# Layer 0's decay in PSUM, layer 1's projection in the prologue, a one-hot selector with step zero, and layer 1's softplus spread over the scan loop

## The diff under test

Five things. (1) Layer 0's decay is written to two PSUM banks instead of SBUF and read there by the scan; B has one bank, y one, and dBu has four buffers for both layers. (2) The taps of layer 1's convolution come as one row, are spread by TensorE and multiplied by VectorE, where a table of 128 rows was loaded and multiplied by GpSimd; half of in_proj1 goes ahead of the first scan. (3) The selector of 768 KB becomes a one-hot of 96x32, whose column is read with step zero over 128 columns; loads are reordered, and the Hadamard matrix comes apart from the packed inputs. (4) Layer 1's softplus is spread over ScalarE's and GpSimd's loop, and its last two operations go to VectorE behind the second norm. (5) The bias of both softplus inputs is added by TensorE, the first norm goes from VectorE to ScalarE, and the gating product to GpSimd.

```diff
+NB = 4
+        B0, Y0, DA0 = 0, 4, (1, 6)
-        sel = sb("sel", [3 * BC, BC, P], BF16)
+        onehot = sb("onehot", [3 * BC, BC], BF16)
-        dBu = sb("dBu", [P, 2, NH, L])
+        dBu = sb("dBu", [P, NB, NH, L])
+        def pickrow(n):
+            return onehot[:, n:n + 1].broadcast_to([3 * BC, P])
...
 # loads
-            sp.dma_start(pb2[:], a["pb2"]).then_inc(sm("ld_b2"), 16)
-            sp.dma_start(taps1, a["taps1"]).then_inc(sm("ld_taps1"), 16)
-            sp.dma_start(sel[:], a["sel"]).then_inc(sm("ld_sel"), 16)
+            for i in range(3):
+                sp.dma_start(onehot[i * BC:(i + 1) * BC], a["identb"][0:BC, 0:BC]).then_inc(sm("ld_sel"), 16)
+            sp.dma_start(taprow.rearrange("p (c d) -> p c d", c=DC + 1), a["taps1"][0:1]).then_inc(sm("ld_taps1"), 16)
+            sp.dma_start(pb2[:], a["pb2"][:, 0:PB2A]).then_inc(sm("ld_b2"), 16)
+            sp.dma_start(hadw[:], a["pb2"][:, PB2A:]).then_inc(sm("ld_had"), 16)
...
 # GpSimd, bmul
-                if n >= 2:
-                    pool.wait_ge(sm("scan_done"), n - 1)
-                pool.tensor_tensor(dBu[:, k % 2], du[ly], Bs[...], ALU.mult)
+                if n >= NB:
+                    pool.wait_ge(sm("scan_done"), n - NB + 1)
+                pool.tensor_tensor(dBu[:, n % NB], du[ly], Bs[...], ALU.mult)
...
-            pool.tensor_tensor(taps1[:, 0:DC], taps1[:, 0:DC], inw[1].unsqueeze(1).broadcast_to([P, DC, DI]), ALU.mult)
             for k in range(1, DS):
                 bmul(0, k)
+                if k in (11, 13, 14):
+                    log1p_rest1((11, 13, 14).index(k))
+            pool.wait_ge(sm("zt_ready"), 1)
+            pool.tensor_tensor(xn[:], zt[:], xn[:], ALU.mult).then_inc(sm("sz0_ready"), 1)
-            # here: the subtractions and sums of layer 1's softplus, delta[1] and du[1]
...
 # ScalarE, exp_dA
+                if ly == 0 and k >= 2:
+                    act_e.wait_ge(sm("scan_done"), k - 1)
+                if ly == 1:
                     act_e.wait_ge(sm("scan_done"), n - 2)
                 for h in range(NH):
-                    ins = A(dA[:, n % 3, h, 1:], delta[ly][:, h, 1:], ACT.Exp, scale=Aneg[:, ly, h, k:k + 1])
+                    to = PS[:, DA0[k % 2], h * L + 1:(h + 1) * L] if ly == 0 else dA[:, n % 3, h, 1:]
+                    ins = A(to, delta[ly][:, h, 1:], ACT.Exp, scale=Aneg[:, ly, h, k:k + 1])
...
 # ScalarE, in layer 0's loop
             for k in range(DS):
                 if k + 2 < DS:
                     exp_dA(0, k + 2)
                 if k % 2 == 1 and k // 2 + 2 < NPAIR:
                     copy_B0(k // 2 + 2)
+                if k == 0:
+                    conv_tanh(1)
                 if k == 2:
+                    # the first norm: xn = rstd * x + nmr, two operations
                 if k == 3:
                     # zt = tanh(xn / 2) + 1
+                if k == 4:
                     take_proj(1)
+                if k == 6:
+                    softplus_abs(1)
+                if k == 8:
+                    softplus_rest1()
+                if k == 9:
+                    # y1 and the mask of u1
+                if k == 10:
+                    # eye2
+            act_e.wait_ge(sm("rest1_ready"), 1)
+            softplus_ln(1)
...
 # TensorE
+            def dt_bias(ly):
+                for h in range(NH):
+                    pe.matmul(PS[:, dt_bank[ly], h * L:(h + 1) * L], ident, chan[:, ly, h, cb_dt:cb_dt + 1].broadcast_to([P, L]),
+                              start=(h == 0), stop=False, skip_group_check=True)
-                if m >= 2:
-                    pe.wait_ge(sm("Bs_ready"), m - 1)
+                if m >= 1:
+                    pe.wait_ge(sm("Bs_ready"), m)
                 for i in range(2):
-                    ins = pe.matmul(PS[:, m % 2, i * L:(i + 1) * L], sel[:, 2 * m + i, :], CS[0][:], start=True, stop=True)
+                    ins = pe.matmul(PS[:, B0, i * L:(i + 1) * L], pickrow(2 * m + i), CS[0][:], start=True, stop=True)
...
+            spread_taps()
             x_proj(0)
+            pe.wait_ge(sm("ld_b2"), 16)
+            dt_bias(0)
             dt_proj(0)
             spread_B0(0)
-            spread_B0(1)
             spread_C0(0)
+            in_proj1(0)
             # D * u is added to y
+            spread_B0(1)
             spread_C0(1)
-            in_proj1()
+            in_proj1(1)
             for k in range(DS + 2):
-                if k == 0:
+                if k == 3:
                     x_proj(1)
+                if k == 5:
+                    dt_bias(1)
                 if k == 6:
                     dt_proj(1)
...
 # VectorE
+            def make_taps(i):
+                v.tensor_tensor(taps1[:, 2 * i:2 * i + 2], bank(in_bank[1][i]).rearrange("p (c d) -> p c d", c=2),
+                                inw[1].unsqueeze(1).broadcast_to([P, 2, DI]), ALU.mult).then_inc(sm("taps1_ready"), 1)
...
+                decay = PS[:, DA0[k % 2], :] if ly == 0 else dA[:, n % 3].rearrange("p h t -> p (h t)")
-                v.tensor_tensor_scan(hs[...], dA[:, n % 3], dBu[:, k % 2], 0.0, ALU.mult, ALU.add)
+                v.tensor_tensor_scan(hs[...], decay, dBu[:, n % NB], 0.0, ALU.mult, ALU.add)
...
             for k in range(DS + 1):
                 if k < DS:
                     scan(0, k)
                 if k >= 1:
                     cmul0(k - 1)
-                if k == 0:
+                if k == 1:
                     make_u(1)
-            v.scalar_tensor_tensor(out=xn[:], in0=zt[:], scalar=1.0, in1=xn[:], op0=ALU.add, op1=ALU.mult)
...
             # second norm
+            v.tensor_tensor(delta[1], s_ln, s_relu, ALU.add).then_inc(sm("delta_ready1"), 1)
+            v.tensor_tensor(du[1], delta[1], us[1], ALU.mult).then_inc(sm("du_ready1"), 1)
```

More of the change, by code:

```diff
@@ L64 @@
 PB2 = {"ctx1": LP, "inT1": DI, "xp1": NH * XP, "gateT": KD * E, "ident": P, "had": KD * D}
+PB2A = sum(PB2.values()) - KD * D
 def view(tile, widths, name):
@@ L108, in flamingo_gated_block @@
         ident = view(pb2, PB2, "ident")
-        had = view(pb2, PB2, "had").rearrange("p (k f) -> p k f", k=KD)
+        hadw = sb("hadw", [P, KD * D])
+        had = hadw[:].rearrange("p (k f) -> p k f", k=KD)
         ones = sb("ones", [P, P])
@@ L116, in flamingo_gated_block @@
         Aneg = sb("Aneg", [P, 2, NH, DS])
+        nmr = sb("nmr", [P, NT])
         gates = sb("gates", [P, 4])
@@ L136, in flamingo_gated_block @@
         dA = sb("dA", [P, 3, NH, L])
+        zero = sb("zero", [P, NH, 1])
         BCs = sb("BCs", [P, 2, 2 * L + 2 * OWN])
@@ L161, in flamingo_gated_block @@
         combB = work[:, 3].rearrange("p (i t) -> p i t", i=2)
-        taps1 = sb("taps1", [P, DC + 1, DI])[:]
+        taprow = sb("taprow", [1, DC + 1, DI])[:].rearrange("p c d -> p (c d)")
+        taps1 = sb("taps1", [P, DC, DI])
         stage = [sb(f"stage{i}", [P, FW])[:] for i in range(2)]
@@ L188, in flamingo_gated_block, with z_of @@
         qhT = dBu[:, 1].rearrange("p h t -> p (h t)").bitcast(BF16).rearrange("p (k t) -> p k t", k=HB)
+        def pickrow(n):
+            return onehot[:, n:n + 1].broadcast_to([3 * BC, P])
+        def z_of(ly):
+            return PS[:, dt_bank[ly], :].rearrange("p (h t) -> p h t", h=NH)
         S = {}
@@ L251, in _ @@
             pool.memset(nhalf[:], -0.5)
+            pool.memset(zero[:], 0.0).then_inc(sm("zero_ready"), 1)
             pool.memset(rnd[:], ROUND)
@@ L267, in bmul @@
                 pool.wait_ge(sm("Bs_ready"), NPAIR * ly + m + 1)
-                if n >= 2:
-                    pool.wait_ge(sm("scan_done"), n - 1)
-                pool.tensor_tensor(dBu[:, k % 2], du[ly], Bs[:, m % 2, k % 2:k % 2 + 1, :].broadcast_to([P, NH, L]),
+                if n >= NB:
+                    pool.wait_ge(sm("scan_done"), n - NB + 1)
+                pool.tensor_tensor(dBu[:, n % NB], du[ly], Bs[:, m % 2, k % 2:k % 2 + 1, :].broadcast_to([P, NH, L]),
                                    ALU.mult).then_inc(sm("bmul_done"), 1)
@@ L280, in _, with log1p_rest1 @@
             inverse_root(1)
[L282 to L285, removed]
+            def log1p_rest1(part):
+                if part == 0:
+                    pool.wait_ge(sm("plus1_ready"), 1)
+                    plus1 = s_ln.rearrange("p h t -> p (h t)").rearrange("p (k t) -> p k t", t=P)
+                    link(pool.tensor_tensor(plus1, plus1, ones[:].unsqueeze(1).broadcast_to([P, NH * L // P, P]), ALU.subtract))
+                if part == 1:
+                    link(pool.tensor_tensor(s_abs, s_exp, s_ln, ALU.subtract))
+                if part == 2:
+                    pool.wait_ge(sm("relu_ready1"), 1)
+                    pool.tensor_tensor(s_relu, s_abs, s_relu, ALU.add).then_inc(sm("rest1_ready"), 1)
             pool.wait_ge(sm("du_ready0"), 1)
@@ L363, in take_proj, with softplus_abs, softplus_rest1, softplus_ln @@
                 A(CS[ly][:], PS[0:3 * BC, xp_bank[ly], 0:L], ACT.Copy).then_inc(sm(f"bc1_ready{ly}"), 1)
```

(101 more changed lines are left out.)

44 lines of the change are left out of this document (16 added, 28 removed).

## What the kernel has to compute

```python
def xattn(ctx, z, ...):                       # once for each layer
    x = in_proj(ctx);  u = silu(causal_conv4(x) + conv_b)
    dt_lo, Bm, Cm = split(x_proj(u))
    delta = softplus(dt_proj(dt_lo) + dt_b)   # 256 channels x 256 steps of time
    A = -exp(A_log)                           # 16 states for each channel
    for t in time:
        dA = exp(delta[t] * A)
        state = state * dA + (delta[t] * u[t]) * B[t]
        y[t] = sum over states of state * C[t]
    return (y + D * u) * silu(z)

x = x + tanh(g[0]) * xattn0(ctx, layernorm(x))
x = x + tanh(g[1]) * experts(layernorm(x))    # 64 experts, top 8
x = x + tanh(g[2]) * xattn1(ctx, layernorm(x))
x = x + tanh(g[3]) * hadamard_ternary_ffn(layernorm(x))
```

## The kernel as it stood

| | |
|---|---|
| median of 3 runs | 231.49 us |
| the profiled execution, its own time | 231.05 us |
| span of its slowest core (page) | 229.2 us |
| spans of all cores | 227.2 to 229.2 us |
| mean granted TensorE clock, by core | 0.945 to 0.963 |
| busy: PE, DVE, ACT, POOL | 204.4, 163.9, 97.7, 108.6 us |
| chain that ended last: PE, DVE, DMA, issue, POOL | 68%, 10%, 7%, 5%, 5% |
| of it the experts' matmuls (L703 and L718) | 36% and 18% |
| of it the transfer of `sel` | 7% |

### Its profile

One profiled execution on the slowest core, in us unless ns is written; L12 is line 12 of the kernel. 1 busy time (PEld: TensorE's weight loads), 2 busy tenths in 40 slices (PEclk: granted clock), 3 DMA queues, 4 the chain that ended last, 5 costly groups with the idle time before them and its releaser, 6 DMA issues.

```text
span 229.2 us, 2815 instructions; the slowest of 8 cores (227.2 to 229.2 us)
## 1 busy us (share of the span) xinstructions
PE 204.4 (89%) x1003; PEld 167.3 (73%) x1003; DVE 163.9 (71%) x245; ACT 97.7 (43%) x196; POOL 108.6 (47%) x84
## 2 busy tenths in 40 slices
PE   5927864994897999999999999999999999998894
PEld 5915532662566888888888888888888888876582
DVE  0769399999984858857684865747548548787893
ACT  3387385444961154423534233233234543325321
POOL 1053245544793039556475565565554558141300
PEclk9995999569599999999999999999999999999999
DMA  7999993000000003944444538653440000000000
GB/s 136 275 237 369 318 329 133 1 0 0 0 0 3 0 1 110 321 166 137 137 139 139 152 122 320 195 195 127 168 147 0 0 0 0 3 0 0 0 3 24
DMA packets 4894, 25.27 MB, mean 110 GB/s; under 512 B 680, under 2 KB 808, under 8 KB 4400
## 3 DMA queue, kind: packets, MB, share of 16 engines
q1 hardware_dynamic: 4880, 25.09, 34.0%
HBM read 24.96 MB, written 0.13 MB: 109 GB/s over the span
## 4 chain that ended last, share of the span: by engine, by line
PE 68%; DVE 10%; DMA 7%; issue 5%; POOL 5%; ACT 2%; SPq 1%; POOLq 1%; DVEq 0%; ACTq 0%
PE banks L703 36%; PE banks L718 18%; DMA sel<-in_sel 7%; DVE hs L908 3%; PE banks L627 3%; DVE prod L920 3%; PE banks L579 2%; POOL work L294 1%; POOL work L295 1%; PE banks L592 1%; POOL work L297 1%; PE banks L608 1%; PE banks L616 1%; PE banks L653 1%; POOL rstd L261 1%
## 5 line engine op out<-in xcount | busy, mean ns | idle before, releaser
L703 PE MATMUL banks<-zt,raw 128*128 128x256 f32 x384 | 87.1, 380 | 0.0
L703 PEld LDWEIGHTS banks<-zt,raw 128*128 128x128 f32 x384 | 72.1, 190 | 9.3
L311 POOL TENSOR_TENSOR work<-work 128x512 f32<-128x512 f32 x22 | 37.7, 1714 | 53.6 <-DVE work L1013 53.6
L270 POOL TENSOR_TENSOR dBu<-du,BCs 128x512 f32<-128x512 f32 x31 | 43.8, 1413 | 24.0 <-DVE hs L908 20.7
L908 DVE TENSOR_TENSOR_SCAN hs<-dA,dBu 128x512 f32<-128x512 f32 x32 | 51.5, 1609 | 2.6 <-POOL dBu L270 2.6
L718 PE MATMUL banks<-raw,work 128*128 128x256 f32 x192 | 45.0, 379 | 0.0
L1012 DVE SCALAR_TENSOR_TENSOR work<-work,banks 128x512 f32<-128x512 f32 x24 | 16.5, 686 | 37.1 <-ACT work L490 37.1
L490 ACT ACTIVATE work<-banks 128x512 f32<-128x512 f32 x24 | 14.3, 597 | 62.8 <-PE banks L703 62.8
L718 PEld LDWEIGHTS banks<-raw,work 128*128 128x128 f32 x192 | 36.4, 190 | 5.0
L407 ACT ACTIVATE dA<-delta,Aneg 128x255 f32<-128x255 f32 x64 | 28.7, 501 | 13.4 <-DVE hs L908 13.4
L627 PE MATMUL banks<-prod,pb 128*128 128x256 f32 x64 | 23.0, 497 | 4.6 <-DVE prod L920 4.6
(11 more groups left out here) (199 smaller groups left out, 196.7 us busy)
## 6 DMA issues: line engine op xcount, KB each, us to landing
raw<-in_experts SPq DMA_DIRECT2D x24, 768.0 KB, 5.3
stage<-in_wffn SPq DMA_DIRECT2D x3, 1024.0 KB, 7.8
sel<-in_sel SPq DMA_DIRECT2D x1, 768.0 KB, 15.4
pb<-in_pb SPq DMA_DIRECT2D x1, 745.5 KB, 8.9
taps<-in_taps SPq DMA_DIRECT2D x1, 640.0 KB, 12.3
pb<-in_pb SPq DMA_DIRECT2D x1, 360.0 KB, 5.1
pa<-in_pa SPq DMA_DIRECT2D x1, 306.5 KB, 3.6
out<-u SPq DMA_DIRECT2D x1, 128.0 KB, 1.7
```

The lines of the kernel that those rows point to most:

```text
L270: pool.tensor_tensor(dBu[:, k % 2], du[ly], Bs[:, m % 2, k % 2:k % 2 + 1, :].broadcast_to([P, NH, L]), ALU.mult).then_inc(sm("bmul_done"), 1)
L311: pool.tensor_tensor(av, av, combB[:, c % 2:c % 2 + 1, :].broadcast_to([P, SB, L]), ALU.mult).then_inc(sm("wmul_done"), 1)
L703: ins = pe.matmul(PS[:, 2 * g + s % 2, b * L:(b + 1) * L], w4[:, k, g, b * P:(b + 1) * P], xT[:, k, :], start=(k == 0), stop=(k == KD - 1))
```

## Timing with the edit

The edit saved 4.5% of the run time.

| | before | after |
|---|---|---|
| median of 10 runs | 231.17 us (230.84 to 232.14) | 221.19 us (220.01 to 223.53) |
| ratio of after to before | | 0.9549, 95% interval 0.9528 to 0.9569 |
| span of the profiled execution's slowest core | 229.2 us | 220.9 us |
| busy, DVE | 163.9 us | 149.8 us |

The account below looks back on a forecast made before the run. The prediction took the vector engine to bound the kernel where the change acts. Savings of 5.5 (loop) + 2.5 (scan 0) + 3.0 (between the scans) + 0.7 (tail) = 11.7 us gave 219.8 us, range 215.5 to 224.5.

Parts of the forecast that it names:

- The scan is held by GpSimd's product, and the decay in PSUM frees it: Layer 0's loop: scan of 1.99 us seems held until GpSimd lets go; with decay in PSUM it takes about 1.21.
- A step falls from 2.49 to 1.9 us, with 5.5 of a possible 7.8 us for the loop: Layer 0's loop, steps 2 to 15: 1.21 + 0.66 and gaps per step, saving up to 7.8 us, taken as 5.5.
- ScalarE's added operations stall the loop: Layer 0's loop: softplus and copies between ScalarE's decays, only two fitting in PSUM, cut the saving from 7.8 to 5.5 us.
- Four dBu buffers let GpSimd run ahead: Layer 0's loop: four dBu buffers let GpSimd run ahead, part of the step of some 1.9 us; no size of its own.
- Scan 0 comes 2.5 us earlier, and 3 us more go between it and the third scan: Before the loop: small one-hot and freed vector engine give 2.5 us; reordered convolution and make_u 3 of 5.8 between first scans.
- The stretch behind the loop gives 0.7 us: Vector engine's tail: the gating product leaves it, saving 0.7 us, a size like the 0.66 us product.
- TensorE's half clock could pin the denser loop: Rival for the loop: step sticks to TensorE at clock 0.50, loop saves nothing, only 6 us come; no chance of its own.
- Decays in PSUM could make the loop slower, up to 233 us: Strongest opposite case: decays wait for ScalarE, half-clock loop with bias matmuls grows 0.6 us a step, ending at 233; slower 0.04.
- the largest term: Layer 0's loop, steps 2 to 15: 5.5 us of the 11.7 us forecast saving.

## Looking back

### Why the prediction came out inside its range, and which step of it missed

The main cause of the measured 10.0 us is the place of one operand. Before, the scan read decay and dBu from SBUF, and GpSimd's product, which reads SBUF as well, began 0.36 us ahead of it; scans 2 to 15 took 1.97 us on average instead of 1.21. With the decay alone moved to PSUM (and the banks merged for it) the kernel before fell from 230.86 to 221.73 us, ratio 0.9613 (0.9575 to 0.9651). With the decay alone moved back to SBUF the changed kernel took 230.77 us, no faster than before (1.0005, 0.9964 to 1.0046). The Trainium skill, "SBUF — State Buffer", section "Who interferes with whom", states that a VectorE instruction with two SBUF inputs contends with a GpSimd instruction that reads SBUF, and that one with at most one SBUF input, outside the two-port modes, does not. By that rule a scan with one input in PSUM should keep its lone time, and the trace agrees: 1.22 us under GpSimd's products.

Step by step:

- **The scan is held by GpSimd's product, and the decay in PSUM frees it.** Right, and shown from both sides by the two kernels above. The prediction read it from one row: the scan ended 1.08 us behind the product's end.
- **A step falls from 2.49 to 1.9 us, with 5.5 of a possible 7.8 us for the loop.** The direction was right and the size too small. A step costs 1.71 us where nothing stalls it, and scans 2 to 15 gave 6.8 us on the mean of the cores. The prediction added the lone times of scan and product, 1.21 + 0.66, and gaps; but its own row had a step of 2.49 us where the two took 1.99 + 0.66 = 2.65, as they overlap a little. Taking the held time off the step, 2.49 - (1.99 - 1.21), gives the 1.71.
- **ScalarE's added operations stall the loop.** Right: with the softplus behind the loop the thirteen steps take 22.3 us, in the changed kernel 25.6, and one scan waited 1.1 to 2.1 us for its decay, by the core. Of those 3.3 us only about 1.0 comes back behind the loop (10.88 us from scan 15 to the experts against 11.83). The comparison carries the other differences of the two kernels too; the softplus was not moved by itself.
- **Four dBu buffers let GpSimd run ahead.** They do, and it is worth nothing measurable: with two buffers the kernel took 220.51 us.
- **Scan 0 comes 2.5 us earlier, and 3 us more go between it and the third scan.** This is the step that missed: 0.7 and 0.75 us were measured, 1.45 of 5.5. The prediction took away the waits for the selector and for GpSimd, and didn't add what the change put on TensorE ahead of them. The spread of the taps, 1.98 us, stands in front of x_proj(0), the matmuls that feed the softplus: these start 1.5 us later than before, which takes back most of the 2.2 us by which the way from there to scan 0 became shorter. With five warm-up matmuls fewer ahead of the spread, x_proj(0) started 1.6 us and scan 0 1.7 us earlier (part of that can be chance: with the same prologue and all ten warm-up matmuls, scan 0 started between 19.95 and 21.29 us in four executions). And the second half of layer 1's projection stands behind a spread of B that waits for ScalarE's first copy; issued earlier, it cut the stretch from scan 0 to the third scan from 5.57 to 4.37 us. What the other half of the miss in that stretch is stays open. The one-hot selector alone brought the third scan 1.95 us forward in the kernel before, and some 1.2 us of the time.
- **The stretch behind the loop gives 0.7 us.** It gave 1.5. Part of it is the second norm, which was held by GpSimd's last product in layer 1's softplus (1.66 us for two operations before, 0.73 after); the rest was not taken apart, the move of the gating product to GpSimd included.
- **TensorE's half clock could pin the denser loop.** It did not: between 45 and 50 us the granted clock rose from 0.50 to 1.00 on the slowest core. Nor did half clock set the step in the kernel with the decay alone in PSUM: its steps are 1.71 us between 31 and 34 us, at a granted clock of 0.50, and behind 40 us, at 1.00.
- **Decays in PSUM could make the loop slower, up to 233 us.** They did not: the loop took 3.3 us more than with steps of 1.71 us throughout, and was still 6.8 us shorter than before.

The misses had opposite signs: 4.1 us too much before the loop, 2.2 us too little in and behind it. So 219.8 us stood only 1.4 us under the measured 221.19, and that closeness is in part luck; that the largest term was read from the right mechanism is not.

The parts other than the decay come to little together. Their worth is the difference between the ratios 0.9613 and 0.9549, 0.6% or 1.5 us, and the two intervals just fail to overlap. With the decay back in SBUF they were worth nothing. The taps from one row, the bias matmuls, the first norm on ScalarE and the gating product on GpSimd were not tried one by one. That the profiled executions reach their first expert matmul at 62.99 us (decay alone) and 63.34 us (changed) does not speak against the 1.5 us: the first took 1.1 us less than the median of its kernel, the second 1.5 us more.

### What to carry to other kernels

Where VectorE and GpSimd work side by side, count the SBUF inputs of each VectorE operation: if an operation is longer than its lone time by about the rest of a GpSimd one (here 0.78 us, where GpSimd's product had 0.91 us left), try one of its operands in PSUM before anything is rescheduled. When a change takes a wait away from a prologue, list what it adds to the engine's queue ahead of the same point, as the gain is the difference of the two. And work spread into a loop can stall it where the buffer behind it is shallow: here ScalarE could be only two decays ahead, and a scan waited 1.1 to 2.1 us.

### What the runs showed of the hardware

- The hold works in both directions. With the decay in SBUF and GpSimd free to run ahead, two GpSimd products took 3.88 us together, against 2.5 us with the decay in PSUM, and the scan 1.65 us against 1.21.
- It is not a matter of the scan alone, nor of two SBUF tensors alone: the norm's scaling of a 128x256 tile, with one SBUF tensor in and one out, took 1.36 us in the kernel before where it met a GpSimd product, and 0.41 us where it met none.
- ScalarE's decays are a little shorter into PSUM than into SBUF: 463 ns on average for layer 0's, into PSUM, against 501 ns for layer 1's, into SBUF, both 128x255; with all decays in SBUF the average is 499 ns.
- A one-hot column read with step zero costs TensorE nothing against a stored selector: 98 ns for the load of weights and 272 ns for the matmul on average, in both kernels.
- The clock can differ behind a loop that was only slowed: with the decay back in SBUF the clock granted on core 0 was 0.51 between 60 and 70 us, after TensorE had been busy 5.41 of 10 us in the stretch before at 0.64 (7.41 of 10 us at 1.00 in the changed kernel), and the way from scan 15 to the experts took 14.90 us on the mean of the cores instead of 10.88. What made the clock fall was not tested.
